# Turning one batch's attention by DMA in place of TensorE, normalizing another by tiles, and freeing the spare adds

## The chip, the cores and the metric

The kernel runs on one core of one Trainium2 chip. The metric is the device time of one execution in microseconds. Three timed runs of the kernel before lie between 683.12 and 683.95 us, with a median of 683.58; the profiled execution took 683.55 us, of which the profile's span, from the first to the last instruction, is 681.8.

## What is computed

Four batches of 512 tokens with 512 features pass through a cross attention, whose logits are the normalized tokens, and then through a mixture of experts (8 experts, 2 for each token) with a shared expert beside it.

```python
x = x + xattn(_layernorm(x), ctx_1024, Wq, bq, Wk, bk)
#   query = ctx @ Wq.T + bq;  key = ctx @ Wk.T + bk       (512 x 128 each)
#   attention = softmax(query @ key.T);   result[l, m] = sum_n x_norm[l, n] * attention[m, n]
x = x + ffn(_layernorm(x), gate_w, w_gate, w_up, w_down, sw_gate, sw_up, sw_down, shared_gate_w)
#   probs = softmax(x @ gate_w.T); the top 2 of 8, renormalized, weigh the experts
#   expert: (silu(x @ w_gate[e]) * (x @ w_up[e])) @ w_down[e]              (352 wide)
#   shared: sigmoid(x @ shared_gate_w) * ((silu(x @ sw_gate) * (x @ sw_up)) @ sw_down)   (1408 wide)
```

Products keep f32 accuracy by splitting an operand into a high and a low 16-bit half and adding three products (`PAIRS`).

## The kernel before

Each engine has its own program, written out by hand; semaphores hold them together. In time there are three parts.

**The prologue** (to 48.7 us) does the attention of batch 0 and the softmax of batch 1. The context is turned on TensorE, projected to queries and keys, and multiplied to energies (`project`, `energy`). VectorE takes the row maxima (`row_max`, L966), ACT the exponentials, VectorE scales them (`scale_attn`, L982). `turn_x` (L1425) and `turn_attn` (L1434) transpose the normalized x and the attention on TensorE, four transposes for each of four columns; ACT copies the high half out of PSUM (`x_high`, `attn_high`) and VectorE the low half (`x_low` L961, `attn_low` L987). `mix` (L1451) is the product of both, 12 matmuls for each of four row tiles, and `add_mix` (L993) adds it to x. `add_and_measure` adds a tile and takes its statistics; after the fourth, `variance` and POOL's power (`inverse_deviation`, L609) give all four deviations, and `normalize` (L955) all four tiles. `turn_h_by_rows` (L1461) turns them, `h_high` and `h_low` (L999) store the halves that feed the first shared block. Meanwhile POOL splits the shared expert's first four weight tiles into halves (`split_unit_tile`: L602, then L604).

**Four shared blocks**, one for each batch t (`ffn_block`). Each goes over 11 units j of the shared expert: `product(GATE)`, `product(UP)` (L1594, 12 matmuls each) and, two units behind, `down` (L1609). ACT applies silu, VectorE multiplies (`product`, L1314), ACT and VectorE split the result (`high_part`, `low_part` L1319). After each of the three points of a unit stands what is to be done for the *next* batch b = t + 1; the tables `AT_POINT_FIRST` (t = 0), `AT_POINT` and `AT_POINT_LAST` list it as (unit, point): stages, and every engine goes through the same table in that order. `TILES_AT` does the same for the weight tiles 4 to 10, which ACT (`unit_tile_high`) and VectorE (`unit_tile_low`, L1294) split in block 0. At (1, "up") TensorE turns batch 1's attention, at (2, "gate") it mixes. Batches 2 and 3 go another way: `x_row_halve` and `attn_row_high`, `attn_row_low` (L1009) write the halves row by row, and SP turns them by DMA (`turn_x` L494, `turn_attention` L502: four DMA transposes each). `route` chooses the experts of 512 tokens (some 20 small VectorE steps), `assign` their places, and POOL sends the rows to the experts' regions in DRAM (`send_rows`).

**The expert part** (from 445 us) goes over 39 blocks of 128 rows. Blocks that no expert needs are spare: they hold padding, and their result goes to 128 rows behind the output. `expert_product` (L1642), `expert_down` (L1669), ACT's scaling by the weight (`weigh`, L913), then POOL's indirect DMA that adds to the output (`add_result`, L657). An add waits for the landing of the one before it unless both blocks have the same expert (`same_expert`), because two experts can share a token. The last block's hidden rows are turned on TensorE (`turn_last_hidden`, L1653; `last_hidden_high` L905, `last_hidden_low` L1361).

Of the kernel before, what the change touches and what calls it, by code (L numbers as in the profile page):

```python
# [86 lines left out]
    (2, "up"): [4], (3, "up"): [5], (4, "gate"): [6], (5, "up"): [7], (6, "up"): [8], (7, "up"): [9],  # L87
    (8, "up"): [10],
# [15 lines left out]
def build_xattn_moe(nc, x, ctx_in, w_q, b_q, w_k, b_k, gate_w, w_gate, w_up, w_down,  # L104
# [26 lines left out]
    DUMP = SPARE + (NBLK - MIN_BLK) * P  # L131
    META = H
# [38 lines left out]
    with ExitStack() as stack:  # L171
# [12 lines left out]
        def four_banks(b, stage):  # L184
            return first_two(b) and (b == 0 or stage != "logits") and stage != "assign"
# [45 lines left out]

        attn_rows = normed_own.rearrange("p t h -> p (t h)").bitcast(F16).rearrange("p (t n) -> p t n", t=RT)

        class AttentionPlace:

            def __init__(self, ctx_rows, normed, xnT, expo, attn_space):
                self.ctx_rows, self.normed, self.xnT, self.expo = ctx_rows, normed, xnT, expo
                self.attnT = attn_space.rearrange("p (a t n) -> p a t n", a=2, t=RT)

# [88 lines left out]
        pad_id = sb("pad_id", [P, 1], I32)  # L328
        count = sb("count", [P, E], F32)
# [13 lines left out]
        same_expert = sb("same_expert", [P, NBLK], F32)  # L343
        pad_full = sb("pad_full", [P, E], F32)
# [55 lines left out]
        xT_in = [sem(f"xT_in{b}") for b in range(2, B)]  # L400
        aT_in = [sem(f"aT_in{b}") for b in range(2, B)]
# [14 lines left out]
        def wait_split(eng, j):  # L416
            if j < POOL_TILES:
                eng.wait_ge(split_pool, j + 1)
            else:
                eng.wait_ge(split_dve, j + 1 - POOL_TILES)  # L420

# [6 lines left out]
        def _(sp):  # L428
# [48 lines left out]
            sp.dma_start(place(1).ctx_rows, ctx_in[1].rearrange("(t p) c -> p t c", p=P)).then_inc(ctx1_loaded, 16)  # L477
            load_rows(1, x1_loaded)
# [10 lines left out]
            def turn_x(b):  # L489

                sp.wait_ge(x_row_low, b - 1)
                sp.wait_ge(mix_done, RT * b)
                for i in range(RT):
                    sp.dma_start(by_tile(place(b).xnT, i), hx16[b % 2][:, i, 0:2 * H],  # L494
                                 transpose=True).then_inc(xT_in[b - 2], 16)

            def turn_attention(b):

                sp.wait_ge(energy_done, RT * b + RT)
                for i in range(RT):  # L500
                    sp.wait_ge(a_row_low, RT * (b - 2) + i + 1)
                    sp.dma_start(by_tile(place(b).attnT, i), attn_rows[:, i, :],  # L502
                                 transpose=True).then_inc(aT_in[b - 2], 16)
# [43 lines left out]
            sp.wait_ge(spare_filled, 16 * (NBLK - MIN_BLK))  # L547
# [13 lines left out]
        def _(pool):  # L561
# [9 lines left out]
            def routing_constants():  # L571
# [17 lines left out]
                nc.gpsimd.tensor_copy(pad_row[:, TOKEN:TOKEN + 1], pad_id[:, :]).then_inc(pad_ready, 1)  # L589

            def fill_spare():

                pool.wait_ge(pad_ready, 1)
                for n in range(NBLK - MIN_BLK):
                    pool.dma_start(xs_dram[SPARE + n * P:SPARE + (n + 1) * P, :],
                                   pad_row[:, :]).then_inc(spare_filled, 16)
# [10 lines left out]
            def inverse_deviation(which, b):  # L607
                pool.wait_ge(var_ready[which], b + 1)
                nc.gpsimd.tensor_tensor(rstd[:, which, :], var_eps[:, which, :], minus_half[:, :],  # L609
                                        ALU.pow).then_inc(rstd_ready[which], 1)  # L610

# [66 lines left out]
            pool.dma_start(out[NT:NT + P, :], pad_row[:, 0:H]).then_inc(spare_filled, 16)  # L678
# [17 lines left out]
            pool.wait_ge(spare_filled, 16 * (NBLK - MIN_BLK + 1))  # L696
# [6 lines left out]
        def _(act):  # L703
# [32 lines left out]
            def x_row_halve(b):  # L736
                act.wait_ge(normed_ready[0], RT * b + RT)
                act.wait_ge(rows_sent[b - 2], 16 * TOP_K * RT)
                nc.scalar.copy(hx16[b % 2][:, :, 0:H], place(b).normed).then_inc(x_row_high, 1)

            def attn_row_high(b, n):
                act.wait_ge(inv_ready, RT * b + n + 1)
                if n == 0:
                    act.wait_ge(x_row_low, b - 1)
                nc.scalar.activation(attn_rows[:, n, 0:S], place(b).expo[:, n, :], ACT.Copy,
                                     scale=inv_sum[:, n:n + 1]).then_inc(a_row_high, 1)

            def halve_high(b):
                act.wait_ge(normed_ready[1], RT * b + RT)
                if b >= 2:  # L750
                    act.wait_ge(rows_sent[b - 2], 16 * TOP_K * RT)
                nc.scalar.copy(hx16[b % 2][:, :, 0:H], place(b).normed).then_inc(rows_high, 1)
# [27 lines left out]
            for n in range(RT):  # L780
                exponential(1, n)
            x_high(1, 0)
            x_high(1, 1)
            for c in range(KC):
                h_high(c)
            x_high(1, 2)
            x_high(1, 3)

            def attention(t, j, point):

                b = t + 1
                for stage, i in at_point(t).get((j, point), ()):
# [10 lines left out]
                    elif stage == "attn":  # L803
                        attn_high(b, i)
# [931 lines left out]
```

## Time and profile before

| | |
|---|---|
| median of three runs | 683.58 us (683.12 to 683.95) |
| profiled execution, its span | 683.55 us, 681.8 us |
| busy: PE, PEld, DVE, ACT, POOL | 653.4, 333.1, 301.3, 229.1, 163.6 us |
| the chain that ended last, by engine | PE 75%, DVE 8%, DMA 8% |
| mean granted TensorE clock | 0.989 |
| adds into the output, issue to landing (median) | 4.8 us |

PE is TensorE, PEld its weight loads, DVE is VectorE, POOL GpSimd, SP the engine that issues most DMAs. L955 is line 955 of the kernel. A row of a timeline or of the chain begins with its start and its length in us; in brackets stands the idle time in front and what ended it. The granted clock is given as a share of 2.4 GHz; 0.5 is the lower level of 1.2 GHz.

### The profile page before, as it was taken

How to read it: one execution, taken by the hardware profiler on the slowest of the kernel's cores; microseconds unless marked ns; L12 is line 12 of the kernel's file. 1: busy time of each engine (PE TensorE's matmuls, PEld its weight loads, DVE VectorE, ACT ScalarE, POOL GpSimd, SP SyncE). 2: the span in 40 equal slices, each digit the busy share in tenths (PEclk: the TensorE clock that was granted, in tenths of full speed). 3: DMA queues.
4: the chain of work that ended last, by engine and by line, in shares of the span. 5: the costliest groups of instructions: out<-in, count | busy, mean ns of one | idle time of the engine just before them, and what ended most of it. 6: DMA issues, size and time to landing. Idle time of an engine off the chain costs nothing.

```text
span 681.8 us, 10320 instructions
## 1 busy us (share of the span) xinstructions
PE 653.4 (96%) x3426; PEld 333.1 (49%) x3426; DVE 301.3 (44%) x703; ACT 229.1 (34%) x341; POOL 163.6 (24%) x134
## 2 busy tenths in 40 slices
PE   8889999999999999999999999999999999999990
PEld 5454444444444444444444444455555555555550
DVE  3998574525523445432549874452222222222220
ACT  3445143313620223630434543432222322222320
POOL 2560180004000004100344360013222222222221
PEclk9989999999999999999999999999999999999996
DMA  8531097313430313430167886447879888878962
GB/s 278 186 92 48 1 304 211 114 58 131 95 61 0 57 37 125 125 63 0 31 169 250 309 302 173 141 118 129 131 128 132 132 131 133 135 126 139 131 74 31
DMA packets 146899, 85.77 MB, mean 126 GB/s; under 512 B 109721, under 2 KB 131481, under 8 KB 146850
## 3 DMA queue, kind: packets, MB, share of 16 engines
q1 hardware_dynamic: 134722, 56.25, 35.6%
q0 software_dynamic: 10544, 27.30, 18.2%
q10 hardware_dynamic: 1584, 1.57, 0.7%
q8 instruction: 31, 0.51, 0.3%
q14 instruction: 18, 0.15, 0.1%
HBM read 32.76 MB, written 27.29 MB: 88 GB/s over the span
## 4 chain that ended last, share of the span: by engine, by line
PE 75%; DVE 8%; DMA 8%; SPq 2%; issue 2%; ACT 1%; POOL 1%; POOLq 0%; ACTq 0%
PE bank L1594 27%; PE bank L1642 16%; PE bank L1609 14%; PE bank L1669 9%; PE bank L1451 5%; DMA hidden<-hT 3%; DMA out<-staging,token_blk 2%; DMA staging<-L_ffn_w_gate 2%; PE bank L1408 1%; SPq L531 1%; DMA arena<-x 1%; PE bank L1417 1%; POOL arena L641 1%; DVE arena L1288 1%; DVE stats L936 1%
## 5 line engine op out<-in xcount | busy, mean ns | idle before, releaser
L1594 PE MATMUL bank<-hT,arena 128*128 128x512 f16 x1056 | 237.7, 379 | 0.5 <-DVE prod L1314 0.5
L1594 PEld LDWEIGHTS bank<-hT,arena 128*128 128x128 bf16 x1056 | 102.6, 98 | 126.2 <-issue 4.6
L1642 PE MATMUL bank<-arena,hx_odd 128*128 x936 | 145.9, 313 | 0.0
L1609 PE MATMUL bank<-arena,hidden 128*128 128x512 bf16 x528 | 120.4, 379 | 0.0
L1642 PEld LDWEIGHTS bank<-arena,hx_odd 128*128 128x128 f16 x936 | 90.8, 97 | 54.0 <-issue 0.9
L657 POOL DMA_INDIRECT out<-staging,token_blk x39 | 61.1, 1566 | 163.5 <-ACT staging L913 133.1
L1351 DVE TENSOR_TENSOR prod<-silu_sb,bank 128x352 f32<-128x352 f32 x39 | 20.3, 521 | 149.8 <-PE bank L1642 149.8
L1669 PE MATMUL bank<-arena,hidden 128*128 (+1 forms) x351 | 82.3, 379 | 3.5 <-DMA hidden<-hT 1.7
L1609 PEld LDWEIGHTS bank<-arena,hidden 128*128 128x128 bf16 x528 | 51.3, 98 | 63.1 <-issue 2.3
L1314 DVE TENSOR_TENSOR prod<-silu_sb,bank 128x512 f32<-128x512 f32 x44 | 30.1, 685 | 73.8 <-PE bank L1594 69.7
L875 ACT ACTIVATE silu_sb<-bank 128x512 f32<-128x512 f32 x44 | 26.2, 595 | 104.4 <-PE bank L1594 104.2
L869 ACT CAST hidden<-prod 128x512 bf16<-128x512 f32 x44 | 26.9, 617 | 86.3 <-DVE prod L1314 86.3
L1669 PEld LDWEIGHTS bank<-arena,hidden 128*128 128x128 bf16 (+1 forms) x351 | 34.2, 98 | 41.0 <-issue 6.1
L913 ACT ACTIVATE staging<-bank,w_blk 128x512 f32<-128x512 f32 x39 | 26.8, 687 | 63.8 <-PE bank L1669 63.8
L1319 DVE TENSOR_TENSOR hidden<-prod,hidden 128x512 bf16<-128x512 f32 x44 | 35.0, 799 | 29.1 <-ACT hidden L869 28.9
L609 POOL TENSOR_TENSOR rstd<-var_eps,minus_half 128x4 f32<-128x4 f32 x8 | 9.7, 1207 | 156.5 <-DVE var_eps L949 156.3
L1451 PE MATMUL bank<-arena 128*128 128x512 f16 x192 | 43.1, 379 | 0.0
L901 ACT CAST hT<-prod 128x352 bf16<-128x352 f32 x38 | 18.4, 484 | 63.5 <-DVE prod L1351 63.5
L1288 DVE TENSOR_TENSOR arena<-staging,arena 128x1408 bf16<-128x1408 f32 (+1 forms) x14 | 23.5, 1679 | 14.8 <-ACT arena L845 14.8
L1451 PEld LDWEIGHTS bank<-arena 128*128 128x128 f16 x192 | 18.8, 98 | 23.0 <-issue 0.6
L845 ACT CAST arena<-staging 128x1408 bf16<-128x1408 f32 (+1 forms) x18 | 25.1, 1398 | 13.4 <-DMA staging<-L_ffn_w_gate 9.9
L892 ACT ACTIVATE silu_sb<-bank 128x352 f32<-128x352 f32 x39 | 18.1, 463 | 28.8 <-PE bank L1642 28.8
(190 smaller groups left out, 512.8 us busy)
## 6 DMA issues: line engine op xcount, KB each, us to landing
staging<-L_ffn_w_gate SPq DMA_DIRECT2D x6, 704.0 KB, 5.2
staging<-L_ffn_w_up SPq DMA_DIRECT2D x6, 704.0 KB, 5.9
arena<-x SPq DMA_DIRECT2D x3, 1024.0 KB, 7.4
out<-arena POOLq DMA_DIRECT2D x3, 1024.0 KB, 4.8
staging<-L_ffn_w_down SPq DMA_DIRECT2D x6, 512.0 KB, 4.8
staging<-L_ffn_sw_gate SPq DMA_DIRECT2D x11, 256.0 KB, 3.1
staging<-L_ffn_sw_up SPq DMA_DIRECT2D x11, 256.0 KB, 3.7
staging<-L_ffn_sw_down SPq DMA_DIRECT2D x11, 256.0 KB, 4.6
```

Of the source, the lines that this page charges most:

```text
L657: nc.gpsimd.indirect_dma_start(out=out[:, :], out_offset=bass.IndirectOffsetOnAxis(ap=token_blk[:, k:k + 1], axis=0), in_=yblk[:, k % 2, : ...
L869: nc.scalar.copy(hidden[:, j % 3, HI, :], prod[:, j % 2, :]).then_inc(hid_hi, 1)
L875: nc.scalar.activation(silu_sb[:, :], gate_ps[:, :], ACT.Silu).then_inc(silu_ready, 1)
L913: nc.scalar.activation(yblk[:, k % 2, :], bank[4 + k % 2][:, :], ACT.Copy, scale=w_blk[:, k:k + 1]).then_inc(y_ready, 1)
L1288: nc.vector.tensor_tensor(arena[:, at + gap:at + gap + n], piece_space[piece_slot(q)][:, 0:n], arena[:, at:at + n], ALU.subtract).then_inc ...
L1314: nc.vector.tensor_tensor(prod[:, j % 2, :], silu_sb[:, :], up_ps[:, :], ALU.mult).then_inc(prod_ready, 1)
L1319: nc.vector.tensor_tensor(hidden[:, j % 3, LO, :], prod[:, j % 2, :], hidden[:, j % 3, HI, :], ALU.subtract).then_inc(hid_lo, 1)
L1451: op = nc.tensor.matmul(att_bank(b, "mix", i)[:, :], place(b).xnT[:, xp, c, i * P:(i + 1) * P], place(b).attnT[:, ap, c, :], start=(c == 0 ...
L1594: op = nc.tensor.matmul(ps[:, :], weights[:, j, wp, kind, c * P:(c + 1) * P], hT[:, t % 2, hp, c, :], start=(c == 0 and s == 0), stop=(c = ...
L1609: op = nc.tensor.matmul(out_ps[i][:, :], hidden[:, j % 3, hp, i * P:(i + 1) * P], weights[:, j, wp, DOWN, :], start=(j == 0 and s == 0), s ...
L1642: op = nc.tensor.matmul(ps[:, 0:I], xT[:, k % X_SLOTS, xp * KC + c, :], arena[:, bass.ds(at + (part_at(0, part) + wp * low_gap(part) + c * ...
L1669: op = nc.tensor.matmul(ps[:, :], hidT[0:n, k % 3, hp, c * P:(c + 1) * P], arena[0:n, bass.ds(at + (DOWN_AT + wp * DN + c * H), H)], start ...
```

## The change

Three things are changed together. First, batch 0's second normalization goes tile by tile: statistics, variance, deviation and normalization of a tile follow its `add_mix`, and the five steps that split the router's weights move from ahead of the softmax of batch 0 to behind its attention. Second, batch 1 takes the way of batches 2 and 3: its x and attention are halved by rows and turned by SP's DMA; `stats1`, `norm1`, `x_halves`, `inverse` and the attention's halves stand in block 0, and its mix moves from unit 2 to unit 4, with two PSUM banks in place of four. POOL's splits of tiles 2 and 3 wait for batch 0's `h_low`, and what follows in block 0 moves back. Third, a spare block counts as having the same expert as a spare block ahead of it, so its add doesn't wait; spare blocks write to two sets of padding rows in turn. The last hidden rows are turned ahead of the last three matmuls of the block before, and ACT copies them ahead of that block's scaling.

```diff
 AT_POINT_FIRST = {
     (0, "gate"): [("logits_before", 0)],
-    (0, "up"): [("route_before", 0), ("x_low", 0)],
-    (1, "gate"): [("attn_lows", 0)],
-    (1, "up"): [("attn", 0), ("attn", 1), ("attn", 2), ("attn", 3)],
-    (1, "down"): [("assign", 0)],
-    (2, "gate"): [("mix", 0), ("mix", 1), ("mix", 2), ("mix", 3)],
-    (2, "up"): [("stats2", 0)],
-    (2, "down"): [("halves_before", 0)],
-    (3, "gate"): [("norm2", 0)],
-    (3, "up"): [("halves", 0)],
-    (8, "up"): [("logits", 0)],
-    (8, "down"): [("route", 0)],
+    (0, "up"): [("route_before", 0)],
+    (0, "down"): [("stats1", 0)],
+    (1, "up"): [("norm1", 0)],
+    (1, "down"): [("x_halves", 0), ("inverse", 0), ("assign", 0)],
+    (2, "gate"): [("attn_high", 0), ("attn_high", 1)],
+    (2, "up"): [("attn_low", 0), ("attn_low", 1), ("attn_high", 2), ("attn_high", 3)],
+    (2, "down"): [("attn_low", 2), ("attn_low", 3)],
+    (3, "down"): [("halves_before", 0)],
+    (4, "gate"): [("mix", 0), ("mix", 1), ("mix", 2), ("mix", 3)],
+    (4, "up"): [("stats2", 0)],
+    (5, "gate"): [("norm2", 0)],
+    (5, "up"): [("halves", 0)],
+    (9, "up"): [("logits", 0)],
+    (9, "down"): [("route", 0)],
 }
...
 TILES_AT = {
-    (2, "up"): [4], (3, "up"): [5], (4, "gate"): [6], (5, "up"): [7], (6, "up"): [8], (7, "up"): [9],
-    (8, "up"): [10],
+    (2, "up"): [4], (3, "up"): [5], (4, "gate"): [6], (6, "gate"): [7], (7, "gate"): [8], (8, "gate"): [9],
+    (9, "gate"): [10],
 }
...
@@ sync
+            sp.wait_ge(x0_loaded, 16)
             load_rows(1, x1_loaded)
...
-            for j in range(2, 8):
+            for j in range(2, 6):
+                load_unit_tile(j)
+            turn_x(1)
+            load_unit_tile(6)
+            turn_attention(1)
+            for j in range(7, 9):
                 load_unit_tile(j)
             turn_h(1)
-            for j in range(8, UT):
+            for j in range(9, UT):
                 load_unit_tile(j)
...
@@ gpsimd
             split_unit_tile(0)
             split_unit_tile(1)
+            for i in range(RT):
+                inverse_deviation_of_tile(i)
+            pool.wait_ge(hlo_ready, KC)
+            for j in range(2, POOL_TILES):
+                split_unit_tile(j)
             inverse_deviation(0, 1)
-            pool.wait_ge(normed_ready[0], RT * 2)
-            split_unit_tile(2)
-            inverse_deviation(1, 0)
-            pool.wait_ge(normed_ready[1], RT)
-            for j in range(3, POOL_TILES):
-                split_unit_tile(j)
             inverse_deviation(1, 1)
             fill_spare()
...
@@ scalar
-            for n in range(RT):
+            for n in range(RT - 1):
                 exponential(1, n)
-            x_high(1, 0)
-            x_high(1, 1)
             for c in range(KC):
                 h_high(c)
-            x_high(1, 2)
-            x_high(1, 3)
+            exponential(1, RT - 1)
...
+            last_hidden_high()
             weigh(NBLK - 2)
-            last_hidden_high()
             weigh(NBLK - 1)
...
@@ vector
+                    nc.vector.tensor_tensor(same_place[:, 1:NBLK], same_expert[:, 1:NBLK], ended[:, 0:NBLK - 1, E - 1],
+                                            ALU.add)
...
-                return nc.vector.bn_stats(stats[:, 1, i, :], row_tile(0, i))
+                nc.vector.bn_stats(stats[:, 1, i, :], row_tile(0, i)).then_inc(stats_done[1], 1)
+                dve.wait_ge(stats_done[1], i + 1)
+                nc.vector.memset(carrier[:, 0:1], 0.0)
+                nc.vector.bn_aggr(mean_var[:, 1, i, :], stats[:, 1, i, :]).then_inc(aggr_done[1], 1)
+                dve.wait_ge(aggr_done[1], i + 1)
+                nc.vector.tensor_scalar(var_eps[:, 1, i:i + 1], mean_var[:, 1, i, 1:2], EPS, None,
+                                        ALU.add).then_inc(var_ready[1], 1)
...
             add_and_measure(0)
-            normalize(0, 1)
-            add_and_measure(1)
-            add_and_measure(2)
-            add_and_measure(3).then_inc(stats_done[1], 1)
-            variance(1, 0)
+            for i in range(1, RT):
+                add_and_measure(i)
+                normalize_tile(i - 1)
             row_max(1, 2)
-            row_max(1, 3)
-            normalize(1, 0)
-            scale_attn(1, 0)
+            normalize_tile(RT - 1)
             for c in range(KC):
                 h_low(c)
-            scale_attn(1, 1)
-            scale_attn(1, 2)
+            row_max(1, 3)
+            dve.wait_ge(x1_loaded, 16)
...
@@ tensor
             energy(1, 2)
+            pe.wait_ge(gw_step, 5)
             energy(1, 3)
-            turn_x(1, 0)
-            turn_x(1, 1)
             turn_h_by_rows(0)
-            turn_x(1, 2)
-            turn_x(1, 3)
...
                 for c in range(DC):
                     n = chunk(c)
+                    if k == NBLK - 2 and c == DC - 1:
+                        turn_last_hidden()
```

## Rows read from the trace of the kernel before

**Rows 1.** TensorE's timeline: start, us, engine, line, tiles, count, idle before
```profile
44.19 3.00 PE L1461 MATMUL bank<-ident,arena 128*128 128x128 f32 x16 [2.62 <-DVE arena L955]
...
60.97 2.36 PE L1434 MATMUL bank<-ident,hx_odd 128*128 128x128 f32 x16 [1.09 <-DVE arena L961]
```

**Rows 2.** The chain that ended last, in order of time: start, us, what
```profile
48.72 2.59 PE bank L1594 x12
...
66.12 10.36 PE bank L1451 x48
```

**Rows 3.** Busy time by windows: length, PE, PEld, DVE, ACT, POOL, PEclk, DMA, GB/s
```profile
16.50:17.62 1.12, 0.89 (x3) 0.06 (x1) 0.98 (x7) 0.00 (x0) 0.00 (x0) 1.00 1.14 324
...
45.00:48.00 3.00, 3.00 (x16) 2.98 (x15) 2.93 (x7) 1.92 (x5) 2.35 (x2) 0.50 0.51 146
55.30:59.35 4.05, 4.05 (x21) 1.82 (x19) 3.67 (x18) 1.88 (x2) 0.00 (x0) 1.00 0.01 2
66.85:68.50 1.65, 1.65 (x9) 0.75 (x8) 1.45 (x12) 1.26 (x1) 0.00 (x0) 1.00 0.00 0
```

**Rows 4.** Timelines of the prologue, TensorE and VectorE
```profile
28.45 10.52 PE L1451 MATMUL bank<-arena 128*128 128x512 f16 x48
...
38.37 0.69 DVE L1218 BATCH_NORM_STATS2 stats<-arena 128x6 f32<-128x512 f32 x1
```

**Rows 5.** Timelines of POOL and VectorE where both work
```profile
30.27 3.10 POOL L604 TENSOR_TENSOR arena<-staging,arena 128x1536 bf16<-128x1536 f32 x1
31.70 1.70 DVE L949 TENSOR_SCALAR var_eps<-mean_var 128x4 f32<-128x4 f32 x1
...
45.57 1.46 POOL L602 CAST arena<-staging 128x1536 bf16<-128x1536 f32 x1 [2.02 <-DVE arena L955]
...
349.38 6.13 POOL L641 TENSOR_TENSOR arena<-staging,arena 128x1408 bf16<-128x1408 f32 x2 [6.34 <-ACT arena L845]
349.86 2.94 DVE L1319 TENSOR_TENSOR hidden<-prod,hidden 128x512 bf16<-128x512 f32 x1 [6.45 <-ACT hidden L869]
```

**Rows 6.** Durations of two lines: ns min/median/max, first and last start us
```profile
L949 DVE TENSOR_SCALAR var_eps<-mean_var x8: 169/170/1699, 13.4 to 325.7; 128x4 f32<-128x4 f32 x8
...
L1319 DVE TENSOR_TENSOR hidden<-prod,hidden x44: 681/692/2936, 65.5 to 440.1; 128x512 bf16<-128x512 f32 x44
```

**Rows 7.** Timelines of VectorE and ACT: steps that move or come anew
```profile
28.79 2.46 DVE L936 BATCH_NORM_STATS2 stats<-arena 128x6 f32<-128x512 f32 x4
...
43.59 1.92 DVE L955 TENSOR_SCALAR arena<-arena,mean_var,rstd 128x512 f32<-128x512 f32 x4
...
80.35 1.89 ACT L752 CAST arena<-arena 128x2048 f16<-128x2048 f32 x1
...
82.71 1.75 DVE L1294 TENSOR_TENSOR arena<-staging,arena 128x1536 bf16<-128x1536 f32 x1
84.98 2.28 DVE L1015 TENSOR_TENSOR arena<-arena 128x2048 f16<-128x2048 f32 x1
...
189.50 1.41 DVE L1009 SCALAR_TENSOR_TENSOR arena<-arena,inv_sum 128x512 f16<-128x512 f32 x2
```

**Rows 8.** SP's timeline: issuing four DMA transposes, twice
```profile
96.62 11.29 SPq L512 DMA_TRANSPOSE hT<-hx_odd  x4
...
176.42 5.37 SPq L494 DMA_TRANSPOSE arena<-arena  x4
```

**Rows 9.** The transposes of L494 near 176 us, from issue to landing
```profile
DMA to landing us min/median/max: 3.2/3.2/3.4
```

**Rows 10.** Timelines of ACT, TensorE and POOL at the end
```profile
662.10 0.69 ACT L913 ACTIVATE staging<-bank,w_blk 128x512 f32<-128x512 f32 x1 [3.05 <-PE bank L1669]
663.90 2.12 PE L1669 MATMUL bank<-arena,hidden 128*128 x9 [1.50 <-DVE hidden L1361]
664.91 1.55 POOL L657 DMA_INDIRECT out<-staging,token_blk  x1 [4.02 <-DMA out<-staging,token_blk]
670.34 1.56 POOL L657 DMA_INDIRECT out<-staging,token_blk  x1 [3.88 <-DMA out<-staging,token_blk]
```

More of the change, by code:

```diff
@@ L184, in four_banks @@
         def four_banks(b, stage):
-            return first_two(b) and (b == 0 or stage != "logits") and stage != "assign"
+            return first_two(b) and (b == 0 or stage not in ("logits", "mix")) and stage != "assign"
         def att_bank(b, stage, i):
@@ L343, in build_xattn_moe @@
         same_expert = sb("same_expert", [P, NBLK], F32)
+        same_place = sb("same_place", [P, NBLK], F32)
         pad_full = sb("pad_full", [P, E], F32)
@@ L399, in build_xattn_moe @@
         a_row_high, a_row_low = sem("a_row_high"), sem("a_row_low")
-        xT_in = [sem(f"xT_in{b}") for b in range(2, B)]
-        aT_in = [sem(f"aT_in{b}") for b in range(2, B)]
+        xT_in = [sem(f"xT_in{b}") for b in range(1, B)]
+        aT_in = [sem(f"aT_in{b}") for b in range(1, B)]
         hT_in = [sem(f"hT_in{b}") for b in range(1, B)]
@@ L420, in wait_split, with halves_of_x, ln_count @@
                 eng.wait_ge(split_dve, j + 1 - POOL_TILES)
+        def halves_of_x(b):
+            return hx16[0 if b == 1 else b % 2]
+        def ln_count(which, b):
+            return b + 1 if which == 0 else RT + b
         def row_tile(b, i):
@@ L743, in attn_row_high @@
                 if n == 0:
[L744 to L745 removed]
+                    act.wait_ge(x_row_low, b)
+                nc.scalar.activation(place(b).attn_rows[:, n, 0:S], place(b).expo[:, n, :], ACT.Copy,
                                      scale=inv_sum[:, n:n + 1]).then_inc(a_row_high, 1)
@@ L1181, in _ @@
             statistics(0, 0)
+            row_max(0, 0)
             normalize(0, 0)
+            row_max(0, 1)
+            scale_attn(0, 0)
+            row_max(0, 2)
+            scale_attn(0, 1)
+            row_max(0, 3)
+            scale_attn(0, 2)
+            x_low(0, 0)
+            scale_attn(0, 3)
+            for c in range(1, KC):
+                x_low(0, c)
+            for c in range(KC):
+                attn_low(0, c)
+            row_max(1, 0)
+            row_max(1, 1)
             gw_ps = bank[7][:, 0:KC * NL].rearrange("p (k e) -> p k e", k=KC)
@@ L1195, in _ @@
             nc.vector.tensor_copy(gw3[:, :, 2, :], gw_rest[:, 1, :, :]).then_inc(gw_step, 1)
-            row_max(0, 0)
-            row_max(0, 1)
-            scale_attn(0, 0)
-            row_max(0, 2)
-            scale_attn(0, 1)
-            row_max(0, 3)
-            scale_attn(0, 2)
-            x_low(0, 0)
-            scale_attn(0, 3)
-            for c in range(1, KC):
-                x_low(0, c)
-            for c in range(KC):
-                attn_low(0, c)
-            dve.wait_ge(x1_loaded, 16)
-            statistics(0, 1)
-            row_max(1, 0)
-            row_max(1, 1)
             def add_and_measure(i):
@@ L1253, in attention @@
                         attn_row_low(b, i)
-                    elif stage == "attn_lows":
-                        for c in range(KC):
-                            attn_low(b, c)
                     elif stage == "mix":
@@ L1264, in attention @@
                         read_logits(b)
-                    elif stage == "x_low":
-                        scale_attn(b, RT - 1)
-                        for c in range(KC):
-                            x_low(b, c)
                     elif stage == "logits_before":
@@ L1537, in _ @@
             turn_x(0, 3)
-            pe.wait_ge(gw_step, 5)
             project(1, 1)
@@ L1541, in _ @@
                 turn_attn(0, c)
+            pe.wait_ge(qk_ready, 4)
+            pe.wait_ge(gw_loaded, 32)
+            for c in range(KC):
+                op = nc.tensor.transpose(bank[7][:, c * NL:(c + 1) * NL], gw_rows[:, c * P:(c + 1) * P],
+                                         ident[0:NL, 0:NL])
+            op.then_inc(gw_turned, 1)
             energy(1, 0)
```

105 lines of the change are left out of this document (60 added, 45 removed).

## Prediction

> **What bounds the kernel now.** The page was read first (where its chain of work spends the span), then the chain in order of time for the first 80 us, each engine's timeline there, the busy time by windows with the granted clock, the durations of single lines, SP's own queue, and the timelines of the last 20 us. TensorE is busy for 653 of 682 us; what the change touches lies at the two ends, where TensorE waits.
>
> In the prologue the chain runs over VectorE. Batch 0's second normalization is one step for all four tiles: TensorE has nothing from 41.57 until `turn_h_by_rows` at 44.19, whose 16 transposes take 3.00 us [rows 1], because the granted clock is 0.50 from 45 to 48 [rows 3]. The first gate product starts at 48.72 [rows 2] and ends 2.59 later, at 51.31. The next wait, 1.09 us up to 60.97, is that of `turn_attn(1)`, whose 16 transposes follow VectorE's `x_low` and take 2.36 [rows 1]. Then comes mix(1), 10.36 us from 66.12 [rows 2]; from there to the end of block 0 TensorE does not stop.
>
> At the end the last two adds into the output start only when the add before has landed [rows 10]. By the reference the experts get 529, 574, 526, 500, 502, 468, 474 and 523 rows, so 36 of the 39 blocks are real and blocks 36 to 38 are spare.
>
> **The end: 4.2 us less.** Adds 37 and 38 follow a spare block, so `same_place` lets them go without the landing in front. Block 37 is scaled at 662.10 + 0.69 = 662.79, but its add starts at 664.91, and block 38's at 670.34 [rows 10]. `turn_last_hidden` goes ahead of the last three matmuls of `expert_down(37)`, and `last_hidden_high` ahead of `weigh(37)`: 0.69 us of ACT leaves the path and the transposes start some 0.4 sooner, so the last `expert_down` moves from 663.90 [rows 10] to about 662.9. With its 2.1, the scaling's 0.7 and 0.3 for the hand-over, add 38 starts at about 666.1, which is 4.2 earlier. Its other condition, the landing of add 36, is met before 664.91, for add 37 waited for just that. Bounds: 3.2 (nothing from the reordering) to 4.6.
>
> **The prologue: 4.3 us less on VectorE.** The five steps on the router's weights took some 1.1 us of VectorE's chain ahead of the softmax of batch 0 (the window at 16.5 of [rows 3]). They move behind `attn_low(0)`, and the first `row_max` goes into the wait for the deviation. I credit 1.15: mix(0) starts at 27.3 in place of 28.45 [rows 4]. To hold back batch 1's x until batch 0's has landed delays the loads of tiles 0 and 1, which POOL needs only past 22 us; cost 0, and if that cover failed it would be POOL's split that is late, not TensorE.
>
> The moved steps now run at 28.5, beside POOL's split of tile 1 (27.4 to 32.05, its start taken 1.4 us earlier than now). There VectorE can be held: at 31.70 `var_eps` took 1.70 until POOL's 3.10 us subtraction was over, and at 349.86 a `low_part` took 2.94 beside another [rows 5], where their medians are 0.17 and 0.69 [rows 6]. No row shows steps as small as the router's beside POOL; I take them as held, because `var_eps`, the nearest, is only four numbers wide. So they end at 32.65, not 29.5.
>
> The Trainium skill (GPSIMD Engine Reference, Key points) says that POOL shares its SBUF interfaces with VectorE and contends with instructions in a two-port mode or with two SBUF inputs, whatever their width; that speaks against this change, which puts many of these beside POOL. By that rule the moved steps and `route` are held, as in the sum here; without it rival (a) holds.
>
> Each tile then costs 1.33 us for add and statistics ([rows 4] has the second half of such a pair; the pairs follow each other at 1.33) and about 0.35 for aggregate and variance: 6.7 for four. Three normalizations of 0.47 (1.92 for four, [rows 7]), a `row_max` of 0.6 and part of POOL's deviation lie between. Tile 3 is normalized at 42.05 and turned at 42.6; four casts and four `h_low` at 0.61 end at 45.4, against 49.7 now. Gate(0) ends at 46.1 in place of 51.31.
>
> **Block 0 on TensorE.** The 16 transposes of `turn_x(1)` and the 16 of `turn_attn(1)` are gone. From 46.1 come the logits (0.8), the places (0.2) and ten products of 2.59: with no wait TensorE would reach mix(1,0) at 73.0. By the same work the kernel before stands at 66.12 + 6 x 2.59 = 81.66 [rows 2]. So 8.6 us is the most that the front can give.
>
> **Block 0 on the path that decides.** POOL's split of tiles 2 and 3 starts when `h_low` ends, 45.4, and takes 2 x (1.46 + 3.10) [rows 5] and gaps, to 54.9. The reading of the logits and `route` fall into it; now `route` has 4.05 us beside an idle POOL [rows 3]. A held operation gets in only when POOL's current one ends, so the wide part of `route` starts at 55.0 and ends at 58.4 (54.4 if the small ones aren't held: the other bound). From there VectorE works in order: statistics of batch 1, 2.46 and 0.6 [rows 7]; product(1) 0.65; 0.45 of POOL's deviation; normalization 1.9; two low parts 1.3; ACT's cast of the rows, 1.89, of which 0.65 isn't covered; their low half 2.28 [rows 7]; the inverse sums 1.1; `assign` 1.6 [rows 3]; product(2) 0.65; two `attn_row_low` 1.4; tile 4's low half 1.75 [rows 7]. That is 16.7, so 75.1.
>
> On SP, `load_unit_tile(6)` waits for that tile, issues three loads in 1.45 us, and only behind it may `turn_attention(1)` issue. Four transposes take 5.37 us to issue, the last starting 4.05 after the first [rows 8], and land 3.2 us later [rows 9]: 83.9, or some 85 if tile 6's data pass first (768 KB, 2.4 us at the 324 GB/s of [rows 3], half of it hidden). I take 84.5. `turn_x(1)` is out by 75 and lands unseen. Behind the waiting SP stand only tiles 7 and 8, due two steps later. Behind ACT's cast, which waits for the normalization, stands silu(2) and with it gate(3), but up(3) waits longer for product(2). So TensorE, held by products 1 and 2, reaches mix(1,0) at about 80 and waits 4 to 5 us.
>
> mix(1) thus starts 84.5 - 81.66 = 2.85 us later than now. A wait of 2.62 us is followed in the trace by the clock at 0.50 for 3.0 us, which lose 1.5 [rows 1, 3]; I add 1.5 (bounds 0 and 2). In the rest of block 0 batch 1's statistics, norm and halves come one to two steps later beside TensorE's products; POOL's four further small stores come ahead of `send_rows(0)`, for which nobody waits before block 1. Cost 0, bounds 0 and 1.5 (tile 9 loads behind `turn_h(1)`).
>
> **Sum.** -4.2 (end) + 2.85 (mix late) + 1.5 (clock) = +0.15. The profiled run took 683.55 us (its span of 681.8 and 1.75 around it), the median of the runs is 683.58: 683.7.
>
> **Rivals.** (a) Only wide operations are held. `route` then ends 4.0 us sooner and mix(1) starts at 80.5: -4.2 - 1.2 + 1.5 gives 679.7 us, with 677.5 to 681.5 around it. For it: both held rows that are long are so beside work they had to wait out once, while `route` could slip its steps between POOL's. Against: `var_eps` waited 1.5 us for a 0.17 us step [rows 5, 6]. (b) The transposes land before TensorE comes: 683.55 - 4.2 - 8.6 = 670.8. Against: the chain above would have to be 9 us shorter. (c) Slower: the transposes behind tile 6 go as `turn_h(1)` went behind tile 7, 11.29 us to issue in place of 5.37 [rows 8]; the last lands 6 us later, mix(1) starts at 90: 689.5 us. It decides from a landing past 85.7, where the front's loss exceeds the end's gain by 0.2%. For it: a tile's load is issued just ahead in both. Against: POOL's stores and row sends, which ran beside `turn_h(1)`, aren't out yet at 77. (d) The end doesn't do what it says, since two adds in flight slow each other by what they overlap: +4.2, 687.9. Against: an add lands 4.8 us after its issue by the median that the page gives, and blocks that share an expert already go 5.5 us apart; the two would overlap for some 2 us of latency at most.
>
> **How the numbers follow.** Forecast 0.46, of which 0.34 lie within 0.2% and 0.06 on each side; (a) 0.30; (b) 0.04; (c) 0.14, most of it at 685 to 688; (d) 0.06. 0.2% (1.4 us) is about what a measurement of this kernel can tell from no change. Faster 0.40, same 0.34, slower 0.26. The range takes in (a) and the nearer part of (c), 677.5 to 686.5; the forecast's own is 682.0 to 685.5.
>
> **What would show it.** Right: batch 0's last `h_low` ends near 45.4; `route` in block 0 is stretched to about 58 beside POOL's split; TensorE waits for a DMA ahead of mix(1), which starts near 84 at clock 0.5; adds 37 and 38 start some 2.6 us apart. Wrong: a mix(1) that starts before 80, a `route` that isn't stretched, or a last add still behind a landing.

## The result and the profile after

The changed kernel takes 687.6 us (median of four runs, 685.5 to 688.0) against 683.8 for the kernel before, run beside it: a ratio of 1.0051, 95% interval 1.0029 to 1.0073, so 2.0 to 5.0 us slower. A second comparison gave 1.0048 (1.0026 to 1.0069). 683.7 was forecast, with 677.5 to 686.5 as the range: the time is above it. The profiled execution is the fastest of the four, 685.5 us, with a span of 683.7 against 681.8 before.

Three points on TensorE's timeline split the span. They are the start of mix(1), the first product of the experts, and the last one. Between the last two, where the change touches nothing, the executions differ by up to 2 us (212.8 to 214.9 over the fourteen traces of this case), so the three stretches are read apart.

| | before | after | difference |
|---|---|---|---|
| mix(1) starts (before: 65.95 and six products of 2.59, for equal work) | 81.49 | 83.82 | +2.3 |
| mix(1) takes | 10.52 | 12.21 | +1.7 |
| first product of the experts | 445.22 | 451.14 | +5.9 |
| from there to the last gate and up of block 38 | 212.95 | 212.79 | -0.2 |
| from there to the end of the span | 23.6 | 19.8 | -3.9 |

The points of this table are read from TensorE's timeline. The prediction read mix(1) from the chain, which gives its first 0.17 us to the product ahead (66.12 and 10.36 [rows 2], so 81.66 for equal work). TensorE's timeline of before (start us, us taken, engine, line, operands):

```profile
48.56 2.75 PE L1594 MATMUL bank<-hT,arena 128*128 128x512 f16 x12
...
65.95 10.52 PE L1451 MATMUL bank<-arena 128*128 128x512 f16 x48
...
445.22 9.11 PE L1642 MATMUL bank<-arena,hx_odd 128*128 x60
```

And TensorE's timeline of after, from gate(0) to that product; idle time and what ended it stand in brackets:

```profile
43.57 2.75 PE L1623 MATMUL bank<-hT,arena 128*128 128x512 f16 x12 [1.17 <-DVE hT L1029]
...
57.13 0.18 PE L1532 MATMUL bank<-mask,earlier 128*128 128x32 bf16 x1 [2.24 <-DVE mask L1087]
57.33 2.75 PE L1623 MATMUL bank<-hT,arena 128*128 128x512 f16 x12
61.60 2.76 PE L1623 MATMUL bank<-hT,arena 128*128 128x512 f16 x12 [1.52 <-DVE prod L1344]
...
71.42 2.76 PE L1623 MATMUL bank<-hT,arena 128*128 128x512 f16 x12 [1.42 <-DVE prod L1344]
...
83.82 12.21 PE L1484 MATMUL bank<-arena 128*128 128x512 f16 x48 [4.46 <-issue]
...
132.83 5.35 PE L1623 MATMUL bank<-hT,arena 128*128 128x512 f16 x24 [0.54 <-DVE arena L1324]
...
246.00 0.19 PE L1505 MATMUL bank<-gw,hT 128*128 128x27 bf16 x1 [0.41 <-DMA hT<-arena]
351.00 0.19 PE L1505 MATMUL bank<-gw,hT 128*128 128x27 bf16 x1 [0.20 <-DMA hT<-hx_odd]
...
451.14 9.11 PE L1671 MATMUL bank<-arena,hx_odd 128*128 x60
```

The prologue is shorter, as forecast: gate(0) starts at 43.57 where it started at 48.56. Then TensorE waits five times in 30 us, 9.9 us in all (0.28 of it ahead of a `down`), and has nothing of the 5.0 left at mix(1), which starts 2.3 us late and begins at half clock. In the busy time by windows (length, then busy time and instructions of PE, PEld, DVE, ACT and POOL, the granted clock, DMA share, GB/s) the clock is 0.53 ahead of 87 and 1.00 behind 88:

```profile
84.00:87.00 3.00, 3.00 (x9) 1.14 (x8) 0.00 (x0) 0.00 (x0) 0.00 (x0) 0.53 0.75 228
88.00:95.00 7.00, 7.00 (x35) 3.14 (x32) 2.08 (x3) 0.00 (x0) 0.00 (x0) 1.00 0.00 0
```

In the timeline above, the 0.54 at 132.83 is tile 9's. SP's own queue shows both places where a transfer stands behind another:

```profile
74.38 0.38 SPq L453 DMA_DIRECT2D staging<-L_ffn_sw_gate  x1
74.80 0.51 SPq L453 DMA_DIRECT2D staging<-L_ffn_sw_up  x1
75.35 0.51 SPq L456 DMA_DIRECT2D staging<-L_ffn_sw_down  x1
75.96 5.88 SPq L517 DMA_TRANSPOSE arena<-arena  x4
...
110.05 11.12 SPq L527 DMA_TRANSPOSE hT<-hx_odd  x4
121.22 1.33 SPq L453 DMA_DIRECT2D staging<-L_ffn_sw_gate  x1
```

The attention transposes wait for the load of tile 6. At 121 tile 9's load waits for `turn_h(1)`, whose four transposes take 11.1 us to issue as they did before [rows 8]; its data then land about 6 us after each issue, ACT begins to split it at 129.50, and VectorE's half ends at 132.77:

```profile
131.01 1.76 DVE L1324 TENSOR_TENSOR arena<-staging,arena 128x1536 bf16<-128x1536 f32 x1 [5.92 <-ACT arena L882]
```

At the end the adds 37 and 38 no longer wait for a landing (POOL, at the end; [rows 10] has them 5.4 us apart):

```profile
669.44 1.55 POOL L689 DMA_INDIRECT out<-staging,token_blk  x1 [2.59 <-ACT staging L943]
671.97 1.55 POOL L689 DMA_INDIRECT out<-staging,token_blk  x1 [0.98 <-ACT staging L943]
```

So the change gives 3.9 us at the end and loses 5.9 in front of the experts. My theory: the front is set by VectorE's chain, held beside POOL's splits, then by SP's order, then by the half clock that TensorE's wait brings, and last by tile 9. The rivals are that the end gives less than it seems, and that the traffic of the queues, not their order, makes the landings late.

### The profile page after: what moved, and what is told of

Same layout as the page of the kernel before. It is cut to its first block, busy times and chain, and to the rows that moved or that the text cites. A ratio compares the mean times of both kernels' runs of the same rounds, so it can differ in the third digit from the quotient of the medians.

```text
span 683.7 us, 10271 instructions
## 1 busy us (share of the span) xinstructions
PE 650.8 (95%) x3394; PEld 327.5 (48%) x3394; DVE 305.8 (45%) x703; ACT 229.6 (34%) x338; POOL 165.3 (24%) x142
## 4 chain that ended last, share of the span: by engine, by line
PE 68%; DVE 10%; DMA 8%; SPq 5%; issue 3%; ACT 3%; POOL 1%; ACTq 0%; DVEq 0%
PE bank L1623 22%; PE bank L1671 17%; PE bank L1638 11%; PE bank L1700 10%; PE bank L1484 5%; DMA hidden<-hT 3%; SPq L527 2%; DMA staging<-L_ffn_w_gate 2%; PE bank L1438 2%; DMA arena<-x 1%; SPq L551 1%; PE bank L1447 1%; POOL arena L673 1%; DMA staging<-L_ffn_sw_down 1%; DVE arena L985 1%
## 5 line engine op out<-in xcount | busy, mean ns | idle before, releaser
L1484 PE MATMUL bank<-arena 128*128 128x512 f16 x192 | 44.8, 390 | 4.5 <-issue 4.5
L636 POOL TENSOR_TENSOR rstd<-var_eps,minus_half 128x4 f32<-128x4 f32 x7 | 7.6, 1086 | 170.7 <-DVE var_eps L979 170.7
```

The source lines that it names most:

```text
L1484: op = nc.tensor.matmul(att_bank(b, "mix", i)[:, :], place(b).xnT[:, xp, c, i * P:(i + 1) * P], place(b).attnT[:, ap, c, :], start=(c == 0 ...
```

## The experiments

Each kernel was timed against the kernel before. The table also has, from each trace, the two points that say what became of the front.

| kernel | time against before, us (95%) | mix(1) starts, takes | first expert product |
|---|---|---|---|
| changed kernel, first comparison | +3.5 (2.0 to 5.0) | 83.82, 12.21 | 451.14 |
| changed kernel again | +3.3 (1.8 to 4.7) | 83.65, 12.21 | 450.97 |
| end alone | -4.2 (-6.0 to -2.5) | - | 445.25 |
| front alone | +5.3 (3.9 to 6.8) | 84.12, 13.34 | 451.56 |
| split of tile 3 after route | +0.9 (-0.5 to 2.4) | 82.08, 13.00 | 449.36 |
| both splits after route | 689.6 us, one run | 85.87, 13.28 | 453.97 |
| attention ahead of tile 6 | -2.1 (-3.3 to -0.8) | 81.43, 10.52 | 447.18 |
| tile 9 first | +1.8 (0.3 to 3.4) | 84.45, 12.65 | 451.25 |
| kept busy | +2.4 (1.0 to 3.9) | 85.37, 10.52 | 450.76 |
| mix later, tile 9 first | -4.3 (-5.9 to -2.7) | 85.94, 10.52 | 445.27 |
| all four edits | -4.4 (-6.0 to -2.9) | 81.99, see below | 443.24 |
| all four, tile 6 moved | -7.1 (-8.4 to -5.9) | 82.12, 10.52 | 441.96 |
| the same, statistics moved | -6.3 (-7.5 to -5.1) | 82.83, 10.52 | 443.33 |

In the last four kernels of the table two products more (5.18 us) stand ahead of mix(1): by equal work its time of before is 86.67 there. "All four edits" are mix(1) one step later, tile 9 first, the split of tile 3 after `route`, and the attention ahead of tile 6.

**The end and the front, each alone.**

```diff
-            turn_last_hidden()
             expert_down(NBLK - 1, down_from)
...
+                    if k == NBLK - 2 and c == DC - 1:
+                        turn_last_hidden()
...
-                    ...(out=table[:, 3, 1:NBLK], in0=same_expert[:, 1:NBLK], scalar=-16.0,
+                    ...(out=table[:, 3, 1:NBLK], in0=same_place[:, 1:NBLK], scalar=-16.0,
```

These are the main lines of the end: the first kernel is the kernel before with all of the end, the second the changed kernel with all of it taken back.

> The kernel before with the change's end alone: the spare fills with two tokens, the second pad tile in the output, same_place, and the last transposes and the last cast ahead of the last three matmuls and of weigh(37). Theory (the end gives what the sum said, and all that the change loses lies in block 0): add 38 starts near 666.1, the time is 4.2 us under the kernel before, 679.5 us. Rival (two adds in flight slow each other, or the last stage waits for something else): 0 to 2 us less, 681.8 to 683.8 us, and the changed front then costs only 4 to 6 us.

> The changed kernel without its end: one token for all spare fills, one pad tile, same_expert alone, the last transposes and cast where they were. Theory (the two halves of the change lie apart and add up: end -4.2, all together +3.3): the front alone costs 7.5 us, 1.1% over the kernel before, with add 38 again some 5 us behind add 37. Rival (the end's gain is partly lost in the changed kernel, or the front costs only what the sum said, 4.3 us): 0.5 to 0.8% over the kernel before.

The end alone gives 4.2 us, as expected; its front is untouched (445.25). From the last gate and up to the end of the span, the traces have 20.2 us for it and 19.6 to 19.9 for the changed kernel's two traces and the best one below, against 23.6 and 23.9 for the two kernels without the end. That is 3.4 to 4.3 us less, 3.9 in the changed kernel's first trace. The front alone costs 5.3 us by the times, less than the 7.5 expected and within the rival's 3.4 to 5.5; its trace has the first expert product 6.3 late, more than the 4.3 of the prediction's sum. The 7.5 was the +3.3 of the changed kernel and the 4.2 of the end put together. The two parts add to +1.1, with +3.3 and +3.5 measured for both; the intervals allow for that, so the times don't decide between the two expectations.

**Held beside POOL.**

```diff
             pool.wait_ge(hlo_ready, KC)
-            for j in range(2, POOL_TILES):
-                split_unit_tile(j)
+            split_unit_tile(2)
+            pool.wait_ge(mask_ready, 1)
+            split_unit_tile(3)
```

> The changed kernel, but POOL waits for route's mask before it splits tile 3. Theory (a VectorE operation beside POOL's split is held to the end of POOL's instruction, and VectorE's chain sets when mix(1) starts): the 128x32 product of route that took 2.81 us takes 0.2, route ends near 55.2 in place of 57.8, mix(1) starts near 81.8 in place of 83.8, 2 us less than the changed kernel: 685.5 us. Rival (the landing of the attention transposes is set by the traffic of the queues, not by VectorE): route is shorter, mix(1) still starts at 83.8, no change. Second rival: the held step only moves, the normalization of batch 1 is held beside the later split and ends at 64 as now; no change either.

The second kernel has the wait ahead of both splits.

> The changed kernel, but POOL waits for route's mask before it splits tiles 2 and 3, so that no split lies beside route. Theory (route's small steps are held to the end of POOL's instruction): the 128x4 step exp_in that took 2.17 us takes 0.17 as in the kernel before, and route ends near 52.0, 5.8 sooner than in the changed kernel; batch 1's deviation then waits behind the splits on POOL, so mix(1) starts at 82.5 to 84 and the time hardly moves. Rival (exp_in is long by itself there, or by something other than POOL): it still takes 2.2 us and route ends at 54 or later.

VectorE of after, two steps of `route`, and POOL beside it:

```profile
47.78 2.17 DVE L1062 TENSOR_SCALAR exp_in<-logits 128x4 f32<-128x4 f32 x1
...
51.80 2.81 DVE L1073 TENSOR_TENSOR probs<-exp_out,soft_inv 128x32 f32<-128x32 f32 x1
```

```profile
46.83 3.10 POOL L631 TENSOR_TENSOR arena<-staging,arena 128x1536 bf16<-128x1536 f32 x1
...
51.45 3.10 POOL L631 TENSOR_TENSOR arena<-staging,arena 128x1536 bf16<-128x1536 f32 x1
```

The same two steps with no split beside them, in the kernel with both splits after `route`:

```profile
47.24 0.17 DVE L1062 TENSOR_SCALAR exp_in<-logits 128x4 f32<-128x4 f32 x1
...
50.38 0.19 DVE L1073 TENSOR_TENSOR probs<-exp_out,soft_inv 128x32 f32<-128x32 f32 x1
```

In after each ends within 0.06 us of POOL's instruction (49.95 and 49.93; 54.61 and 54.55), and both are back at 0.17 and 0.19 when the split is gone. With tile 3's split alone moved, `probs` takes 0.19, `route` ends 1.8 us sooner and mix(1) starts 1.7 sooner (82.08), in an execution that reached `h_low` 0.7 us later than after's: the chain on VectorE does set it. With both moved, the hold is gone but the time isn't (689.6 us, one run): gate(2) waits 3.17 us for POOL's split, the normalization waits 4.91 us for a deviation that now stands behind both splits, and mix(1) starts at 85.87. My 82.5 to 84 had left out that gate(2) needs tile 2, and `route` ends at 54.6, not 52.0, since two things stand between its steps: ACT's exponential (49.31 to 49.54) and `product(0)`, for which VectorE waits till 49.21.

**SP's order.**

```diff
             turn_x(1)
-            load_unit_tile(6)
             turn_attention(1)
-            for j in range(7, 9):
+            for j in range(6, 9):
```

> The changed kernel, but SP issues the attention transposes of batch 1 ahead of the load of tile 6. Theory (they land late because they stand behind that load, which waits for the split of tile 4): the first goes out near 72, the last near 77.7, right after the last low part at 76.3, and lands near 81.1; mix(1) starts 2.7 us sooner: 684.9 us. Rival (issue and landing are slow by the traffic, whatever stands ahead): they go out earlier but land at 83 to 84, no change. If tile 6 then came late, a wait would show at the product of tile 6 or 7.

SP's queue and TensorE's timeline of this kernel:

```profile
74.02 5.43 SPq L517 DMA_TRANSPOSE arena<-arena  x4
```

```profile
81.43 10.52 PE L1483 MATMUL bank<-arena 128*128 128x512 f16 x48 [1.89 <-issue]
```

mix(1) starts 2.4 us sooner, close to the 2.7 expected, and the rival (traffic) falls. The gain is larger, 4.0 us at the first expert product, because the wait of 1.89 us is followed by no half clock (10.52 in place of 12.21); by the ratios it is 5.5. The load that was put behind the transposes doesn't come late here, but tile 9's wait stays (0.99 us).

**The half clock.**

```diff
...
+                if i == 0 and b == 1:
+                    for _ in range(20):
+                        nc.tensor.matmul(att_bank(b, "mix", 0)[:, :], weights[:, 4, HI, GATE, 0:P],
+                                         hT[:, 0, HI, 0, :], start=True, stop=True)
...
```

The lines left out move the wait for this bank's readers ahead of these products.

> The changed kernel with 20 more products of 128x512 (4.3 us at full clock) into the bank that mix(1,0) overwrites, issued in the wait ahead of mix(1); their sums are thrown away. Theory (the clock falls because TensorE is idle there, and this costs 2 to 3 us beside the late start itself): mix(1) starts where it does now, 83.8 to 84.3, at clock 1.0, and takes 10.4 us in place of 12.2: 2 to 3 us less than the changed kernel on the same chip. Rival (the clock falls for another reason, or the term is as small as the 1.5 us of the sum): 0 to 1.5 us less.

```profile
85.37 10.52 PE L1488 MATMUL bank<-arena 128*128 128x512 f16 x48 [1.43 <-DMA arena<-arena]
```

With the idle time filled, mix(1) runs at clock 1.0 and takes 10.52: the clock falls because TensorE idles there, and 1.7 us (12.21 less 10.52) is what it costs in the changed kernel's traces. But the transposes landed 1.6 us later (TensorE waited till 85.37), so the time barely moved, 0.9 us by the ratios, and the run decides nothing on the time. The four transposes took 7.15 us to issue, against 5.9 to 6.3 in five traces with the same order in SP's queue and TensorE idle; in the window from 78 to 83 the queues moved 184 GB/s, not the 236 and 222 of the changed kernel's two traces. "Mix later", where TensorE is as busy there, has 7.14. But 6.77 stands in a sixth trace with TensorE idle (both splits after `route`), and with the transposes ahead of tile 6's load they took 5.43 beside a TensorE that worked until 79.5. Whether its products slow the transposes is open.

The term is larger elsewhere: in the front alone mix(1) takes 13.34, 2.8 us more than at full clock, and the granted clock is 0.50 from 83 to 89.6.

**Tile 9, and the kernel once more.**

```diff
-            for j in range(7, 9):
+            for j in range(7, 10):
                 load_unit_tile(j)
             turn_h(1)
-            for j in range(9, UT):
+            for j in range(10, UT):
```

> The changed kernel, but SP issues the load of tile 9 ahead of the transposes of h of batch 1. Theory (tile 9 is late because its load stands behind transposes that take 11.1 us to issue): the wait of 0.54 us ahead of the product of tile 9 goes, 0.6 us less than the changed kernel with its refill: 687.0 us, and the logits of batch 1 don't wait, for the transposes landed 13 us before them. Rival (tile 9's load is slow by the traffic of row sends and stores at that time, not by its place): the wait stays, no change, or the transposes land later and the logits wait: 0 to 2 us more.

> The changed kernel once more, unchanged, as the base for the three beside it and for a second trace. Theory (the length of the stretches at clock 0.50 around the wait for mix(1) differs from execution to execution, and that is why three of its four runs were 2 us longer than the profiled one): 0.3 to 0.6% over the kernel before, mix(1) starts at 83.5 to 84.5 after a wait of 4 to 5 us, with 3 to 7 us at clock 0.50 near it. Rival (the spread comes from the expert part, from landings of the hidden rows): the stretch at 0.50 is 3.3 us as in the first trace, and the waits after 460 us differ.

The wait ahead of tile 9's product is gone, and from the end of mix(1) to the first expert product this kernel takes 354.3 us where both traces of the changed kernel take 355.3: 1.0 us, of which some 0.4 came at a wait for `prod` near 394 us, 0.34 against 0.73 in the first of them. The transposes of h go out 8 us later and nobody waits. By the times (-1.5 against the changed kernel) the intervals overlap. The changed kernel's second trace has the same front (83.65, 12.21, 450.97), a wait of 1.28 for tile 9, and another stretch of clock 0.50, from 56.5 to 60.0, that costs nothing, since TensorE waits for VectorE afterwards. Its span is 1.0 us longer than the first's for the experts' middle stretch (214.1 in place of 212.8): here the rival was right, that is where these two executions differ. TensorE's waits for the hidden rows' landings are 2.1 us there, 1.5 in the first trace. In the front alone tile 9's load stands behind `turn_h(1)` too, and there is no wait for it: mix(1) ends 1.4 us later there, and the first expert product comes only 0.4 later. So the half clock and tile 9 don't simply add.

**Versions that beat both.**

```diff
-    (4, "gate"): [("mix", 0), ("mix", 1), ("mix", 2), ("mix", 3)],
-    (4, "up"): [("stats2", 0)],
-    (5, "gate"): [("norm2", 0)],
-    (5, "up"): [("halves", 0)],
+    (4, "down"): [("mix", 0), ("mix", 1), ("mix", 2), ("mix", 3)],
+    (5, "gate"): [("stats2", 0)],
+    (5, "up"): [("norm2", 0)],
+    (5, "down"): [("halves", 0)],
```

> The changed kernel with mix(1) one step later, behind up(4) and down(2), its statistics, normalization and halves one point each behind it, and the load of tile 9 ahead of the transposes of h. Theory (the front loses only because TensorE comes to mix(1) 4.5 us too early, and that wait brings the half clock): TensorE reaches mix(1) at 84.5, after the landing at 83.8, with no wait and no half clock: 6 to 7 us less than the changed kernel, 0.6 to 0.9% under the kernel before. Rival (the wait moves to what hangs on mix(1): the transposes of h, tile 8 or 9, the logits of batch 1): less than 3 us gained, with a wait of some us on TensorE between 100 and 140.

> As the run before, and with the two further edits that were tried alone: POOL splits tile 3 after route's mask, and the attention transposes go ahead of the load of tile 6. Theory: TensorE reaches mix(1) at 82.8, by then its operands have landed (79.6), so the earlier landing itself gives nothing more; what gives is that VectorE's chain ends 1.8 us sooner and with it the waits ahead of the product of tiles 2 and 3: 7 to 9 us less than the changed kernel, 0.8 to 1.1% under the kernel before. Rival: the same as for the run before, or tile 6, whose load is now behind four transposes, comes late: a wait ahead of the product of tile 6 and a result that is no better than that run.

Mix(1) one step later, with tile 9 first, is worth 5.9 us at the first expert product and 7.6 by the ratios; against tile 9 first alone it is 6.0 and 6.1. It waits 0.53 us and runs at full clock. This front only equals that of before (445.27 and 445.22): the waits ahead of it, 4.3 us for `route`, `prod` and `hidden`, have eaten most of the shorter prologue, and gate(0) ran at half clock in this trace (4.44 us in place of 2.75). All four edits bring the first expert product to 443.24, but by the times they give no more. TensorE stood in the middle of mix(1):

```profile
89.13 5.35 PE L1484 MATMUL bank<-arena 128*128 128x512 f16 x24 [1.80 <-DVE arena L1023]
```

```profile
84.74 1.76 DVE L1324 TENSOR_TENSOR arena<-staging,arena 128x1536 bf16<-128x1536 f32 x1 [5.47 <-ACT arena L882]
```

VectorE's product(4) and the adds of mix(1) stood behind its half of the split of tile 6. That could start only at 84.74, since ACT's half waited for the data until 83.24: the rival's late tile 6, though it showed as a late add. The next edit takes it out, and one more tries the wait ahead of up(2).

```diff
-    (2, "up"): [4], (3, "up"): [5], (4, "gate"): [6], (6, "gate"): [7], ...
+    (2, "up"): [4], (3, "up"): [5], (4, "down"): [6], (6, "gate"): [7], ...
```

> The run with all four edits, and tile 6 split behind the adds of mix(1) rather than ahead of product(4). In that run product(4) stood on VectorE behind the split of tile 6, which waited for its data, and TensorE waited 1.80 us in the middle of mix(1) for the first add. Theory: this wait goes, and nothing else comes late (tile 6 is needed two steps later): 1.8 us less than that run, 1.0% under the kernel before. Rival (tile 8 loads later, since it waits for the split of tile 6): a wait of 1 to 3 us ahead of the product of tile 8, no gain.

> As the run before, and batch 1's statistics behind product(1) on VectorE rather than ahead of it. In the run with all four edits TensorE waited 1.44 us for product(1), while mix(1)'s operands lay ready 2.4 us before TensorE came. Theory: up(2) starts 1.4 us sooner, the attention transposes land 0.7 to 1 us later, which that slack covers: 1 to 1.4 us less than the run before. Rival (the chain on VectorE that ends in the transposes is again the later one): TensorE waits ahead of mix(1) by what it gained, no change.

The first takes 677.0 us, 0.9896 (0.9878 to 0.9914) of the kernel before, and is the best: mix(1) runs without a gap,

```profile
82.12 10.52 PE L1484 MATMUL bank<-arena 128*128 128x512 f16 x48
...
441.96 9.11 PE L1671 MATMUL bank<-arena,hx_odd 128*128 x60
```

3.3 us ahead of the kernel before at the experts, and 3.8 less from the last gate and up to the end. Of the 1.8 us expected over all four edits 1.3 came at the first expert product: a wait of 0.58 us for the split of tile 7 is new (the rival had tile 8 late). By the times it is 2.7, where the two intervals touch. The other gained nothing: the wait left up(2), and a longer one (2.71 us for 1.44) stands ahead of `down(0)`, whose half of `hidden` is now behind the statistics; the clock falls there too.

## Why the prediction missed

**The end was right.** 4.2 was forecast, within 3.2 to 4.6; 3.9 came by the trace and 4.2 by the times of the end alone. Its parts hold: the last `expert_down` starts 0.8 us sooner after the last product (1.0 forecast), and add 38 follows it by 3.11 us in place of 6.44 (3.1 forecast). Rival (d) is out: two adds 2.5 us apart don't slow each other by anything that shows. From the start of the last add to the end of the span it is 11.4 to 11.8 us in five traces with the new end, 11.5 and 11.7 in two without.

**The prologue and the hold were right.** `h_low` ended at 45.2 (45.4 forecast), gate(0) at 46.3 (46.1), `route` at 57.8 (58.4). The moved steps on the router's weights were held, one for 2.98 us. Rival (a) falls with the 128x4 and 128x32 rows above. The Trainium skill (GPSIMD Engine Reference, Key points; SBUF — State Buffer, Terms) says that VectorE and GpSimd lock the ports they share for a whole instruction. The trace agrees: both steps end with POOL's instruction, to 0.06 us.

**The late mix(1) was right, and a little too large.** 84.5 was forecast, 83.82 came: 2.2 us after the prediction's 81.66, not 2.85. TensorE was to be there at about 80 and to wait 4 to 5 us; it came at 79.36 and waited 4.46. So rival (b) fell, and (c) too: the four transposes took 5.9 us to issue, not 11.29, and the wait ended short of 85.7. That the time lies where (c) put most of its chance (685 to 688) is not (c)'s doing. The cause was the one named, the load of tile 6 ahead of the transposes, as its removal showed.

**The half clock was a little larger, and one term put at nothing was not nothing.** The clock was put at 1.5, with 2.0 as its bound, from one stretch in the trace of before [rows 1, 3]. It cost 1.7 in both traces of the changed kernel, and 2.5 and 2.8 in two kernels whose mix(1) waits the same 4.5 us. One row had been taken for a constant, and it belonged to a wait of 2.62 us where one of 4 to 5 was forecast.

"The rest of block 0: cost 0", with tile 9 named as the bound of 1.5, was the step that failed: from mix(1) to the experts both traces of the changed kernel take 1.9 us more than before. Tile 9's wait is 0.54 us of that in the first and 1.28 in the second, and the run that takes it away needs 1.0 less, some 0.4 of it elsewhere. The row for it was at hand: 11.29 us for `turn_h(1)` [rows 8] was used for rival (c), and never set against the due time of the load that the change puts behind it. The rest in the first trace is two waits of 0.41 and 0.20 ahead of the logits of batches 2 and 3, 0.2 more at the wait for `prod` near 394 (0.73, before 0.51), and 0.16 after each wait (a product takes 2.75 us in the timeline, but in a row the next one starts after 2.59). Other traces with the new front show waits ahead of those logits too (0.15 to 0.61), but not all; what makes these transposes later is not settled.

**The sum.** 2.3 + 1.7 + 1.9 - 3.9 is +2.0, and the profiled execution was 1.9 over that of before: 685.5, in the range. The other three took 2.0 to 2.5 us more, and that is the other half of the 3.9 us between the median and the forecast. I saw one such excess in a second trace (1.0 us, by the experts' stretch), and the longer half clock in other kernels. The granted clock over the whole execution was 0.991 in the profiled run and 0.989, 0.985 and 0.986 in the other three, which would fit the longer half clock. But in the second comparison a run at 0.990 took 687.95 us and one at 0.986 took 686.48, so which of the two made these three runs slow isn't shown. The range left no room for this spread, because the three runs of before lay within 0.8 us; 29 and 35 later ones lie between 682.8 and 688.3 and between 681.3 and 690.1.

## What to carry to other kernels

A gain ahead of a fixed meeting point is worth only what that point lets through: price the latest of all that must meet there, each queue's order included, and move the consumer to where they do. If a step is set behind a slow issue (11 us for four transposes), work out the due time of what stands behind it before calling it hidden. And read a change by fixed points of the trace (here the first and the last product of the experts): that parted a front of 5.9 us and an end of 3.9 where whole times scattered by 2 us and more. Three runs close together don't show how far such times scatter.

## What the hardware showed that was not expected

Steps of a few numbers were held as long as wide ones: 128x4 for 2.17 us (0.17 alone), 128x32 for 2.81 (0.19). In the same stretch a reduction, two reciprocals and `prod`, which reads PSUM, ran at their usual 0.15 to 0.69, and beside a later split four batch statistics took 2.47 as always. And equal waits of TensorE were not followed by equal clocks: with waits of 4.46, 4.57 and 4.51 us at one place the clock was at 0.50 for some 3.4, 6.8 and 6.6 us; in the two longer cases it set in while TensorE still waited, 1.2 and 1.8 us ahead of mix(1). After 1.89 us it didn't come. And at the first product with `mask` it came with a wait of 2.23 us in the second trace of the changed kernel, and not with 2.24 in the first.
